# A quantised feed-forward run as a pipeline over 16 blocks of 128 rows, with the rounding constant taken off in the copy of the transposes

## The diff under test

The stage goes over single blocks. In step i TensorE does the first product of block i, the second of block i - 2, and the transposes of x for block i + 1 and of h for block i - 1. The tiles h, hw, xw, xqT and hqT keep their size and hold two blocks, by turns; xq and hq are gone. TensorE transposes the f32 rows that still carry the rounding constant, four 128 x 128 transposes to a PSUM bank, and ScalarE takes the constant off as it copies them to bf16. The clamps are gone. GpSimd computes the roots of h of block i and of the row variance of block i - 2 together, so that the Newton steps of the layer norm leave VectorE. Each block of x is stored by its own transfer as soon as it is normalised.

```diff
-        h = m.sb("h", [P, QT, INNER])
-        hw = m.sb("hw", [P, QT, INNER])
-        xw = m.sb("xw", [P, QT, D])
-        xq = m.sb("xq", [P, QT, D], BF16)
-        xqT = m.sb("xqT", [P, QT, DK, P], BF16)
-        hq = m.sb("hq", [P, QT, INNER], BF16)
-        hqT = m.sb("hqT", [P, QT, IK, P], BF16)
+        h = m.sb("h", [P, 2, INNER])
+        hw = m.sb("hw", [P, 2, INNER])
+        xw = m.sb("xw", [P, 2, D])
+        xqT = m.sb("xqT", [P, 2, DK, P], BF16)
+        hqT = m.sb("hqT", [P, 2, IK, P], BF16)
...
+        r = m.sb("r", [P, RR, D])
+        a_ps = m.ps("a", [P, 2, 512])
...
+        order = [("x", 0, 0)]
+        for i in range(T + 1):
+            if i + 1 < T:
+                order.append(("x", i + 1, 0))
+            if i >= 1:
+                order += [("h", i - 1, n) for n in range(HB)]
+        a_at = {use: n for n, use in enumerate(order)}
...
+            for u in range(T):
+                sp.wait_ge(normed, u + 1)
+                sp.dma_start(out[:, u, :], core.x[:, u, :]).then_inc(stored, 16)
+            sp.wait_ge(stored, T * 16)
...
+                of, u, n = use
+                rows = hw if of == "h" else xw
+                for k in range(DK):
+                    c = (n * DK + k) * P
+                    mm = pe.transpose(a_ps[:, at % 2, k * P:(k + 1) * P], rows[:, u % 2, c:c + P], core.ident[:, :])
...
+            for i in range(T + 2):
+                if i < T:
+                    first_product(i)
+                if i == 2:
+                    magnitude(1)
+                    pe.wait_ge(signed, 4)
+                    pe.wait_ge(scaled, 2)
+                if i >= 2:
+                    second_product(i - 2)
+                if i + 1 < T:
+                    x_over(i + 1)
+                if 1 <= i <= T:
+                    gelus_over(i - 1)
...
+                act.activation(to, a_ps[:, at % 2, :].rearrange("p (k n) -> p k n", k=DK), ACT.Identity,
+                               bias=round_off[:, :]).then_inc(a_out, 1)
...
-                        act.activation(hq[:, q, :], hw[:, q, :], ACT.Identity, bias=round_off[:, :]).then_inc(rounded, 1)
...
+            for i in range(T + 1):
+                if i < T:
+                    gelus(i)
+                    squares(i)
+                if i + 1 < T:
+                    rows_over(("x", i + 1, 0))
+                if i < 2:
+                    signs(2 + i)
+                if i >= 1:
+                    for n in range(HB):
+                        rows_over(("h", i - 1, n))
...
-                    t = xw[:, q, :]
-                    pool.tensor_scalar(t, t, ROUND - 128.0, ROUND + 127.0, ALU.max, ALU.min).then_inc(x_held, 1)
-                    pool.wait_ge(x_held, b * QT + q + 1)
-                    core.apart(pool)
-                    pool.tensor_scalar(xq[:, q, :], t, ROUND, None, ALU.subtract).then_inc(xq_full, 1)
...
+            def roots(i):
+                of_h, of_rows = i < T, i >= 2
+                if of_h:
+                    pool.wait_ge(sq_full, i + 1)
+                    done(pool.tensor_scalar(both["v"][:, i, 0:1], hs["squares"][:, i:i + 1], 1.0 / INNER, EPS_RMS, ALU.mult, ALU.add))
+                if of_rows:
+                    pool.wait_ge(var_in, i - 1)
+                    done(pool.tensor_scalar(both["v"][:, i, 1:2], mv[:, i - 2, 1:2], EPS_LN, None, ALU.add))
+                some = slice(0 if of_h else 1, 2 if of_rows else 1)
+                v, y, t = both["v"][:, i, some], both["y"][:, i, some], both_t[:, some]
+                done(pool.tensor_scalar(y.bitcast(I32), v.bitcast(I32), -0.5, RSQRT_MAGIC, ALU.mult, ALU.add))
+                for _ in range(3):
+                    done(pool.tensor_tensor(t, y, y, ALU.mult))
+                    done(pool.tensor_tensor(t, t, v, ALU.mult))
+                    done(pool.tensor_scalar(t, t, -0.5, 1.5, ALU.mult, ALU.add))
+                    done(pool.tensor_tensor(y, y, t, ALU.mult))
+                if of_h:
+                    done(pool.tensor_scalar(hs["root"][:, i:i + 1], both["y"][:, i, 0:1], float(np.float32(INNER ** -0.5)), None, ALU.mult))
...
-                        dve.tensor_scalar(hq[:, q, :], hq[:, q, :], 127.0, -128.0, ALU.min, ALU.max).then_inc(hq_full, 1)
...
+            def rounded(u):
+                dve.wait_ge(root_steps, root_at[u])
+                dve.wait_ge(most_in, u + 1)
+                most, levels, root = hs["most"][:, u:u + 1], hs["levels"][:, u:u + 1], hs["root"][:, u:u + 1]
+                step.round(u)
+                step.done(dve.tensor_scalar(most, most, root, EPS_Q, ALU.mult, ALU.max))
+                step.done(dve.reciprocal(levels, most))
+                step.done(dve.tensor_scalar(levels, levels, 127.0, root, ALU.mult, ALU.mult))
+                step.end()
+                if u >= 2:
+                    dve.wait_ge(a_full, a_at["h", u - 2, HB - 1] + 1)
+                dve.tensor_scalar(hw[:, u % 2, :], h[:, u % 2, :], levels, ROUND, ALU.mult, ALU.add).then_inc(hw_full, 1)
+            def summed(u):
+                unit = hs["unit"][:, u:u + 1]
+                sums.round(u, SCALE_STEPS + 1)
+                sums.done(dve.tensor_scalar(unit, hs["most"][:, u:u + 1], scale[:, 1:2], 1.0 / 127.0, ALU.mult, ALU.mult))
+                sums.end()
+                dve.wait_ge(xb_full, u + 1)
+                dve.wait_ge(y_full, u + 1)
+                dve.scalar_tensor_tensor(out=r[:, u % RR, :], in0=y_ps[:, u % 2, :], scalar=unit,
+                                         in1=r[:, u % RR, :], op0=ALU.mult, op1=ALU.add).then_inc(y_out, 1)
+                dve.wait_ge(y_out, u + 1)
+                dve.bn_stats(bn[:, u % 2, :], r[:, u % RR, :]).then_inc(bn_in, 1)
+                dve.wait_ge(bn_in, u + 1)
+                dve.bn_aggr(mv[:, u, :], bn[:, u % 2, :]).then_inc(var_in, 1)
+            def normalised(u):
+                dve.wait_ge(root_steps, root_at[u + 2])
+                dve.tensor_scalar(core.x[:, u, :], r[:, u % RR, :], mv[:, u, 0:1], both["y"][:, u + 2, 1:2],
+                                  ALU.subtract, ALU.mult).then_inc(normed, 1)
...
+            for i in range(T + 3):
+                if i < T:
+                    biased(i)
+                if 1 <= i <= T:
+                    rounded(i - 1)
+                if i >= 3:
+                    normalised(i - 3)
+                if i == 2:
+                    mean_magnitude(1)
+                if 2 <= i < T + 2:
+                    summed(i - 2)
+                if i + 2 < T:
+                    x_rounded(i + 2)
+                if i < T:
+                    greatest(i)
+                if i < 2:
+                    magnitudes_of(2 + i)
+                if i == 1:
+                    magnitude(1)
...
-                sp.dma_start(out.rearrange("(t p) n -> p t n", p=P), x[:, :, :]).then_inc(stored, 16)
-                sp.wait_ge(stored, 16)
...
```

More of the change, by code:

```diff
@@ L2057, in quantised_ffn_stage @@
     T = B * QT
-    H_USES = QT * IC
-    A_USES = 3 * QT
-    FIRST_EVAC = IC - 1
     SCALE_STEPS = 8 + NEWTON_STEPS
-    ROOT_OF_H = 2 + 1 + ROOT_STEPS
+    HB = IK // DK
+    RR = 4
     with ExitStack() as ctx:
@@ L2073, in quantised_ffn_stage @@
         sq = m.sb("sq", [P, INNER], BF16)
-        h = m.sb("h", [P, QT, INNER])
-        hw = m.sb("hw", [P, QT, INNER])
-        xw = m.sb("xw", [P, QT, D])
-        xq = m.sb("xq", [P, QT, D], BF16)
-        xqT = m.sb("xqT", [P, QT, DK, P], BF16)
-        hq = m.sb("hq", [P, QT, INNER], BF16)
-        hqT = m.sb("hqT", [P, QT, IK, P], BF16)
-        xs = {n: m.sb("x_" + n, [P, T]) for n in ("squares", "most", "root", "tmp", "levels", "unit")}
-        hs = {n: m.sb("h_" + n, [P, QT]) for n in ("squares", "most", "root", "tmp", "levels", "unit")}
+        h = m.sb("h", [P, 2, INNER])
[3 more added lines that the diff above has]
+        hqT = m.sb("hqT", [P, 2, IK, P], BF16)
+        xs = {n: m.sb("x_" + n, [P, T]) for n in ("squares", "most", "root", "tmp", "levels", "unit")}
+        hs = {n: m.sb("h_" + n, [P, T]) for n in ("squares", "most", "root", "levels", "unit")}
+        both = {n: m.sb("both_" + n, [P, T + 2, 2]) for n in ("v", "y")}
+        both_t = m.sb("both_t", [P, 2])
+        bn = m.sb("bn", [P, 2, 6])
+        mv = m.sb("mv", [P, T, 2])
         round_off = m.sb("round_off", [P, 1])
-        r = m.sb("r", [P, QT, D])
-        w = m.norm_tiles()
-        a_ps = m.ps("a", [P, 2, 1024], BF16)
+        r = m.sb("r", [P, RR, D])
+        a_ps = m.ps("a", [P, 2, 512])
         v_ps = m.ps("v", [P, 4, 512])
@@ L2096, in quantised_ffn_stage @@
         y_full, y_out = m.sem("y_full"), m.sem("y_out")
-        x_held, xb_full, root_steps = m.sem("x_held"), m.sem("xb_full"), m.sem("root_steps")
-        xs_steps, h_steps, dve_steps = m.sem("xs_steps"), m.sem("h_steps"), m.sem("dve_steps")
+        most_in, var_in, normed, xb_full = m.sem("most_in"), m.sem("var_in"), m.sem("normed"), m.sem("xb_full")
```

(191 more changed lines are left out.)

73 lines of the change are left out of this document (9 added, 64 removed).

## What the kernel has to compute

```python
def bit_linear(x, w, b, dim_in):
    x_norm = x / sqrt(mean(x * x) + 1e-6) * dim_in ** -0.5
    scale = 127.0 / clip(max(abs(x_norm)), 1e-5)               # per row
    x_q = clip(round(x_norm * scale), -128, 127) / scale
    w_q = sign(w) * mean(abs(w))
    return einsum('bsd,od->bso', x_q, w_q) + b

h = gelu(bit_linear(x, w1, b1, 512))                            # 2048 values a row
x = layernorm(x + bit_linear(h, w2, b2, 2048))
```

## Where the time went without the edit

| what | value |
| --- | --- |
| time, median of 3 runs | 2894.69 us (2893.39 to 2897.81) |
| span of the profiled execution, first to last instruction | 2885.0 us |
| mean granted TensorE clock | 0.953 |
| busy over the span: TensorE, VectorE, ScalarE, GpSimd | 85%, 61%, 43%, 12% |
| last stage | from about 2619 us to the end |
| one round of 256 rows in its middle | 25.5 us |

### Profiler output for the unedited kernel

One profiled execution on the slowest core, in us unless ns is written; L12 is line 12 of the kernel. 1 busy time (PEld: TensorE's weight loads), 2 busy tenths in 40 slices (PEclk: granted clock), 3 DMA queues, 4 the chain that ended last, 5 costly groups with the idle time before them and its releaser, 6 DMA issues. The chain is left out here.

```text
span 2885.0 us, 42605 instructions
## 1 busy us (share of the span) xinstructions
PE 2455.7 (85%) x15746; PEld 1904.5 (66%) x15746; DVE 1770.1 (61%) x5079; ACT 1247.3 (43%) x2982; POOL 340.4 (12%) x663
## 2 busy tenths in 40 slices
PE   5889999999983999899999999995888888883774
PEld 4668999999873999566677667763655555561332
DVE  6656667667875566445445544554566666666885
ACT  3434545445434121253444434542544444455664
POOL 3211010000000000000000000001311111102441
PEclk8999999999996999999999999998999999997887
DMA  4101211212005000000000000001000000003001
GB/s 157 63 23 41 70 36 36 70 41 75 30 1 220 1 1 1 1 1 1 1 1 1 1 1 1 1 1 52 5 5 4 5 5 5 5 1 135 1 1 58
DMA packets 41212, 83.41 MB, mean 29 GB/s; under 512 B 4528, under 2 KB 17840, under 8 KB 39856
## 3 DMA queue, kind: packets, MB, share of 16 engines
q1 hardware_dynamic: 41008, 80.70, 7.9%
HBM read 72.30 MB, written 8.39 MB: 28 GB/s over the span
## 5 line engine op out<-in xcount | busy, mean ns | idle before, releaser
L1990 DVE TENSOR_REDUCE s_nmax<-s_a_ps 128x2 f32<-128x512 f32 x256 | 174.2, 686 | 197.5 <-PE s_a_ps L1772 194.4
L651 ACT ACTIVATE s_p<-s_ms,s_nmax 128x256 f32<-128x256 f32 x256 | 128.5, 503 | 192.3 <-DVE s_nmax L754 192.3
L754 DVE CUSTOM_DVE_ANT_0 s_ms<-s_s_ps,s_bias 128x256 f32<-128x256 f32 x256 | 98.2, 422 | 175.9 <-PE s_s_ps L529 175.5
L1375 ACT ACTIVATE l_wo_w<-l_wo_w,s_nmax 128x128 f32<-128x128 f32 (+1 forms) x256 | 114.4, 447 | 197.7 <-DVE s_nmax L1471 196.9
L512 PE MATMUL s_q_ps<-s_xT,s_wh 128*128 128x256 f32 x1024 | 189.5, 285 | 0.0
L1215 PE MATMUL s_s_ps<-l_wqb_w,s_lT 128*128 128x512 f32 x384 | 175.7, 597 | 16.0 <-DVE l_wo_w L1441 15.3
L914 PE MATMUL s_h_ps<-s_xh,s_t 128*128 128x256 f32 x704 | 172.9, 284 | 9.3 <-DVE s_xl L1002 9.3
L1886 ACT ACTIVATE s_pT<-s_s_ps 128x512 f32<-128x512 f32 x256 | 151.6, 606 | 60.2 <-PE s_s_ps L1785 57.9
L562 PE MATMUL s_y_ps<-s_wh,s_oT 128*128 128x512 f32 x512 | 173.0, 399 | 0.0
L914 PE MATMUL s_h_ps<-s_xl,s_t 128*128 128x256 f32 x704 | 172.3, 283 | 0.0
L512 PEld LDWEIGHTS s_q_ps<-s_xT,s_wh 128*128 128x128 f32 x1024 | 165.3, 193 | 6.0 <-issue 0.5
(11 more groups left out here) (304 smaller groups left out, 6688.3 us busy)
## 6 DMA issues: line engine op xcount, KB each, us to landing
s_x_raw<-kept SPq DMA_DIRECT2D x24, 512.0 KB, 3.3
s_c_in<-in_ctx_T SPq DMA_DIRECT2D x32, 256.0 KB, 2.5
l_wqb_w<-in_l_xwq SPq DMA_DIRECT2D x4, 1024.0 KB, 7.7
l_wqb_w<-in_l_xwo SPq DMA_DIRECT2D x4, 1024.0 KB, 9.9
kept<-s_x_raw SPq DMA_DIRECT2D x8, 512.0 KB, 2.7
l_wo_w<-in_l_wo SPq DMA_DIRECT2D x1, 4096.0 KB, 15.6
s_raw<-in_l_w1T SPq DMA_DIRECT2D x2, 2048.0 KB, 10.1
s_raw<-in_l_w2T SPq DMA_DIRECT2D x2, 2048.0 KB, 21.6
```

The lines of the kernel that those rows point to most:

```text
L651: act.activation(p[:, h % PR, q, :], ms[:, h % 2, q, :], ACT.Exp, scale=-1.0, bias=nmax[:, h % PR, q:q + 1], accum_out=den[:, h % PR, q:q ...
L754: dve.tensor_tensor_reduce(ms[:, h % 2, q, :], s_ps[:, h % 2, q * S:(q + 1) * S], bias[:, h // PER % B, :], -SCALE, 3.0e38, ALU.add, ALU.m ...
L1375: act.activation(p[:, h % PR, q, 0:(q + 1) * P], ms[:, h % 2, q, 0:(q + 1) * P], ACT.Exp, scale=-1.0, bias=nmax[:, h % PR, q:q + 1], accum ...
L1990: dve.tensor_reduce(nmax[:, g % 2, :, 2 * pair + e], a_ps[:, n % 2, :].rearrange("p (q k) -> p q k", q=QT), AX_X, ALU.max, negate=True).th ...
```

## On the chip

Faster: a run takes 1.7% less time than it did.

The kernel after takes 2844.38 us (median of 4 runs, 2840.75 to 2847.07), the kernel before beside it 2894.99 us. The ratio is 0.9831, with a 95% interval of 0.9819 to 0.9844. The profiled execution took 2840.75 us with a span of 2839.0 us, 46.0 us less than the span before.

A forecast was written before the change was run, and what follows sets the result against it. It took a loop through all engines to bound the last stage, and VectorE after the change. 37 us from shorter blocks, 10 from the store and 2 from an earlier first product make 49: 2846 us, between 2834 and 2866.

The forecast's parts named there:

- The loop: Last stage before: squares, root, rounding, copy to bf16 (1.99 us a block), clamp, then transposes bound the 25.5 us round.
- The period: Last stage after: VectorE, at 10.0 us, sets the time of a block, about 10.1 us instead of 12.75.
- the transposes: TensorE, per block of the last stage: twenty f32 transposes cost about 2 us, from eight taking 0.79 us.
- The two products: TensorE, per block of the last stage: 3.6 us each, about 9.2 us with the transposes, just below VectorE.
- VectorE's small steps: Scales, sum, row statistics, normalising and x's rounding, per block of the last stage: about 3.8 us with their waits.
- the root of the row variance: GpSimd's root waits for the row variance of two blocks back, runs over 4 us, fits by about 1 us.
- Fill, drain and head: Two or three of sixteen blocks fill and drain; fourteen times 2.65 gives 37 us; first product about 2 us earlier.
- The store: End of the kernel: of 13 us after the store's issue, a block's 256 KB store leaves 3; 10 come back.
- The way to the other side: Last stage: hand-overs stay serial per block, a block takes 14.5 us, giving 2913 us; chance of slower 0.02.

## Afterwards

### Why the prediction was right, and where a step of it was wrong

The prediction was a time of 2846 us, 49 us less than before, and it measured 2844.4, 50.6 us less. By the traces the last stage, the only one changed, lost 45.7 us. That the time was met within 2 us is in part luck: the terms of the forecast add up to 3 us more than the stage lost, and 5 us of the measured difference lie outside the stage, within the scatter of the stages ahead (they ended between 2618.75 and 2629.91 us in the profiles).

**The main cause.** The last stage got 45.7 us shorter because a block of 128 rows takes 10.21 us where it took 12.75 (33 us over the sixteen blocks, with filling and draining), and because the store no longer stands alone at the end (11 us). Before, two blocks shared a round of 25.5 us, in which the work went from one engine to the next and came back. This is one round in the chain of waits of the kernel before (start, duration, engine, tile, line):

```profile
2805.23 2.74 DVE s_h L2371 x4
...
2810.43 2.08 ACT s_h L2222 x4
...
2816.26 2.01 ACT s_sq L2235 x2
...
2822.32 0.23 POOL s_h_root L2291
...
2823.65 2.48 DVE s_hw L2396 x2
...
2828.28 0.17 DVE s_rstd L56
...
2828.47 0.46 DVE s_hq L2406
```

It has 10.9 us on VectorE (biasing, rounding, the Newton steps of the layer norm, clamps, row scaling), 10.3 on ScalarE and 4.3 on GpSimd, and while one works the chain waits for it. After, the steps of different blocks overlap, and each block takes 10.21 us, in which TensorE and VectorE are busy more than nine tenths of the time (9.62 and 9.47 us). This needs the new order of the blocks, the direct transposes and GpSimd's share together:

- Direct transposes alone, in the old order, made the kernel 1.0% slower (29 us). Four f32 transposes fill a PSUM bank, so TensorE filled both banks with half a block and waited 7.07 us until ScalarE, which had four of the round's GELUs first, emptied one. That put TensorE's transposes and product into the chain, at a granted clock that had fallen in the wait.
- The new order with the copy of h to bf16 put back gained only 19 us over the kernel before, of which about 9.5 are the stores: TensorE waited 2.67 us a block for the copy. Of the 1.7 us that a block took longer than in the kernel after, 0.9 are this wait and 0.8 the lower clock behind it.
- With the Newton steps of the layer norm put back on VectorE, the stage took 16.3 us longer.

The direct transposes are worth 26 us of the last stage in the new order and minus 30 in the old one, so no sum of single effects gives the result. That the full banks start the loss of 30 us is read from the waits. It was not tested with a third bank for the transposes, or with ScalarE emptying the banks before its GELUs. The clamps were put back in no run, so their own share is not shown.

**The loop.** The prediction named the chain of hand-overs before as squares, root, rounding, the copy to bf16, clamp and TensorE's transposes. Two of these links do not stand in the chain above: the copy runs beside VectorE's Newton steps, and TensorE is in none of it. So taking the copy away took nothing off the chain of the old round. The kernel with direct transposes in the old order, which was no faster, agrees.

**The period.** The forecast was 10.1 us a block, the trace has 10.21. The step that failed is which engine sets it. I took VectorE, busy 10.0 us, with TensorE staying just below it at 9.2. Measured it is the other way: VectorE needs 9.47 us, and TensorE's chain takes 3.40 + 3.45 us for the products and 3.36 for the transposes. With the maximum taken over half the columns, 1.1 us a block off VectorE, the step stayed 10.21 us; with four matmuls fewer it fell to 9.66. The term that was mis-sized is the transposes: I took 2 us for twenty, from their rate when nothing holds them. They do run at that rate (0.44 us for four), but the turns at two banks with ScalarE, whose copy takes about 0.7 us, add over a microsecond. The two products, taken as 7.2 us, took 6.85. VectorE's small steps were taken as 3.8 us; the rows of before leave 2.8 us of busy time for them, so 1.0 was left for waits, and from start to start they took 3.3. The errors nearly cancelled in the period, and that is luck.

**GpSimd.** The forecast let the root of the row variance go to GpSimd for nothing, if its chain fits into the period by about 1 us. It fits: the row variance is there at 2745.3 us, GpSimd has the root of h at 2749.6, and VectorE takes it up at 2751.0, behind its biasing, so 1.3 us are left. Put back on VectorE, the root made a step 11.71 us and the kernel about 0.7% slower than the kernel after.

**Fill, drain and head.** Sixteen blocks go through the stage. To allow for filling and draining, the forecast counted the gain of fourteen, 37 us, and added 2 us for an earlier start. Sixteen blocks at the measured 2.54 us less would be 40.6 us; from the first product to the last row scaling the gain is 33.2 us, so longer filling and draining took 7.4, where about 5 were allowed. The start gave 1.4 us.

**The store.** 10 us were forecast for many small stores in place of one at the end. The end after the last row scaling fell from 13.5 to 2.5 us, and a store for each round alone, in the kernel before, gained 9.5 us.

**The way to the other side** was that the hand-overs stay serial for each block, with two small PSUM buffers, and a block takes 14.5 us. It did not happen to the change. The kernel with direct transposes in the old order had such a loop, at 15.2 us a block.

### What to carry to other kernels

A change that lets an engine read its input earlier or in a wider type also changes how much of it fits into the buffers behind it; look in the timeline at what the next engine in turn does when the last buffer is full. When two engines are both busy over nine tenths, busy time does not say which sets the period: follow the chain of waits over one period, and take work off each in turn. Work that leaves an engine saves time only if it stood in the chain: here the copy to bf16 did not in the old order and would have in the new one. A large single store at the end of a kernel can be split for its tail alone: here that gave 9.5 us without the rest of the change.

### What the runs showed of the hardware that was not expected

TensorE's time for the same work went with the waits ahead of it. Sixteen 128x512 matmuls of the first product took 3.40 to 3.45 us in the kernel after, where TensorE waits at most 0.34 us at a time once the pipeline is full, at a granted clock of 1.00, the level of 2.4 GHz. With a wait of 2.67 us for the bf16 copy in each step, the same sixteen took 4.96 us in every second step, most of them at a granted clock of 0.50, the level of 1.2 GHz. So behind a wait of 2.67 us the product could take 1.5 us more. With direct transposes in the old order, where TensorE waited 7.07 us, the clock was at 0.50 when it started again, and the product took 4.81 us.

In the kernel after, the clock stayed at 1.00 through 3.36 us in each step in which TensorE did nothing but f32 transposes, with idle times of 0.34 and 0.20 us between them.
